# Four-layer graph network kernel: row sums of the layer norms from accumulated outputs, variances on ScalarE, the masked relation transposed through DRAM, engine orders rewritten

## The diff under test

- `l1_turn_rel` stays for group 0 alone. For the other 30 graphs VectorE transposes `rel` in 32x32 blocks into `SQ` (`rel_blocks`), one DMA spreads it to DRAM, four fetch it back into `SQ`, and ScalarE squares it from there. `l1_out` no longer waits for the norm (after group 0); the norm is needed by `l1_residual`.
- `bn_stats`, `memset` and `bn_aggr` are gone. The row sums come from `accum_out` of the instruction that makes the residual (the Y0 and YO residuals become two instructions of 256 columns each). GpSimd turns the sum into minus the mean (`center`), ScalarE makes two squares with `accum_out` per layer norm (`squares`), and GpSimd makes the scale and shift from these.
- The order of steps is rewritten on PE, ACT, DVE, POOL and SP, in the first turns, the loop and the last turns. TensorE's start has more `hold_clock` products (matmuls whose result is not used): 30+9+17+12+6+7+5+21+12 where there were 16+24+10.

```diff
@@ -954,6 +977,31 @@
                 for k in range(NT):
                     act.activation(o[:, k, :], src[:, k, :], ACT.Identity, bias=small[:, 3, k:k + 1],
                                    scale=small[:, 1, k:k + 1]).then_inc(ready, 1)
+
+            def square_sums(o, src, small, sums, which, ready):
+
+                for k in range(NT):
+                    last = act.activation(o[:, k, :], src[:, k, :], ACT.Square, bias=small[:, 2, k:k + 1],
+                                          scale=SQUARE_SHARE[which],
+                                          accum_out=sums[:, k, 1:2])
+                last.then_inc(ready, 1)
+
+            def squares(g, b, layer):
+                s = f[b]
+                if layer == 0:
+                    act.wait_ge(s["rstd0"], 4 * g + 1)
+                    once(act, s["y_ready"], 2 * g - 1)
+                    square_sums(X1[b], Y0[b], ln0[b], mv0[b], 0, s["mean0"])
+                elif layer == 1:
+                    act.wait_ge(s["rstd_ready"], 8 * g + 1)
+                    square_sums(X2[b], Y[b], ln[b], mv[b], 0, s["mean_ready"])
+                else:
+                    act.wait_ge(s["rstd_ready"], 8 * g + 5)
+                    square_sums(XB[b], Y[b], ln[b], mv[b], 1, s["mean_ready"])
+
+            def squares3(g, b):
+                act.wait_ge(h[b]["rstd3"], 4 * g + 1)
+                square_sums(XR[b], YO[b], ln3[b], mv3[b], 0, h[b]["mean3"])
...
             def l1_rel_hi(g, b):
                 s = f[b]
-                act.wait_ge(s["rel_masked"], g + 1)
+                act.wait_ge(s["rel_masked"], 1 if isinstance(g, int) and g == 0 else 2 * g)
                 copy(flat(yT[b][0]), flat(rel[b])).then_inc(s["rel_hi"], 1)
 
             def l1_norm(g, b):
                 s = f[b]
-                act.wait_ge(s["front_psum"], in_bank(g, "relT"))
+                if isinstance(g, int) and g == 0:
+                    act.wait_ge(s["front_psum"], in_bank(g, "relT"))
+                    turned = pF[b][:, :].rearrange("p (i n) -> p i n", i=NT)
+                else:
+                    act.wait_ge(s["rel_moved"], MOVES * g)
+                    turned = SQ[b]
                 for i in range(NT):
-                    act.activation(SQ[b][:, i, :], pF[b][:, i * N:i * N + N], ACT.Square,
+                    act.activation(SQ[b][:, i, :], turned[:, i, :], ACT.Square,
                                    accum_out=rn[b][:, i:i + 1]).then_inc(s["norm_ready"], 1)
...
-            def statistics(rows_of, count, sums, means, n, done):
-                for k in range(count):
-                    dve.bn_stats(sums[:, k, :], rows_of[:, k, :]).then_inc(done, 1)
-                dve.wait_ge(done, 2 * count * n + count)
-                dve.memset(scratch[:, 0:1], 0.0)
-                for k in range(count):
-                    dve.bn_aggr(means[:, k, :], sums[:, k, :]).then_inc(done, 1)
-
-            def stats0(g, b):
-                dve.wait_ge(f[b]["y0_ready"], g + 1)
-                statistics(Y0[b], NT, st0[b], mv0[b], g, f[b]["mean0"])
-
-            def stats(g, b, layer):
-                n = 2 * g + layer - 1
-                dve.wait_ge(f[b]["y_ready"], n + 1)
-                statistics(Y[b], NT, st[b], mv[b], n, f[b]["mean_ready"])
-
...
-                dve.scalar_tensor_tensor(flat(Y0[b]), flat(E[b]), -1.0, flat(X0[b]), ALU.add,
-                                         ALU.add).then_inc(s["y0_ready"], 1)
+                for k in range(NT):
+                    last = dve.scalar_tensor_tensor(Y0[b][:, k, :], E[b][:, k, :], -1.0, X0[b][:, k, :], ALU.add,
+                                                    ALU.add, accum_out=mv0[b][:, k, 0:1])
+                last.then_inc(s["y0_ready"], 1)
...
+            def rel_blocks(g, b):
+                s = f[b]
+                dve.wait_ge(s["rel_masked"], 2 * g)
+                dve.wait_ge(s["part_hi"], parted(g, "xT1"))
+                dve.transpose(blocks_by_target(SQ[b]), blocks(rel[b])).then_inc(s["rel_masked"], 1)
+
...
                     last = dve.scalar_tensor_tensor(Y[b][:, k, :], pF[b][:, k * D:k * D + D],
-                                                    rn[b][:, NT + k:NT + k + 1], X1[b][:, k, :], ALU.mult, ALU.add)
+                                                    rn[b][:, NT + k:NT + k + 1], X1[b][:, k, :], ALU.mult, ALU.add,
+                                                    accum_out=mv[b][:, k, 0:1])
...
                     last = dve.scalar_tensor_tensor(Y[b][:, k, :], pF[b][:, k * D:k * D + D],
-                                                    dinv[:, k:k + 1], XB[b][:, k, :], ALU.mult, ALU.add)
+                                                    dinv[:, k:k + 1], XB[b][:, k, :], ALU.mult, ALU.add,
+                                                    accum_out=mv[b][:, k, 0:1])
...
-                    dve.tensor_tensor(flat(YO[b]), flat(YO[b]), flat(XR[b]), ALU.add).then_inc(h[b]["yo_ready"], 1)
-                    return
-                dve.wait_ge(h[b]["state_psum"], in_state(g, 2, "hN"))
-                once(dve, h[b]["out_moved"], OUT_MOVES * g)
-                dve.tensor_tensor(flat(YO[b]), pA[b][:, :], flat(XR[b]), ALU.add).then_inc(h[b]["yo_ready"], 1)
-
-            def stats3(g, b):
-                dve.wait_ge(h[b]["yo_ready"], g + 1)
-                statistics(YO[b], NT, st3[b], mv3[b], g, h[b]["mean3"])
+                    rows = YO[b]
+                else:
+                    dve.wait_ge(h[b]["state_psum"], in_state(g, 2, "hN"))
+                    once(dve, h[b]["out_moved"], OUT_MOVES * g)
+                    rows = pA[b][:, :].rearrange("p (k d) -> p k d", k=NT)
+                for k in range(NT):
+                    last = dve.scalar_tensor_tensor(YO[b][:, k, :], rows[:, k, :], 1.0, XR[b][:, k, :], ALU.mult,
+                                                    ALU.add, accum_out=mv3[b][:, k, 0:1])
+                last.then_inc(h[b]["yo_ready"], 1)
...
+            def rel_out(g, b):
+
+                sp.wait_ge(f[b]["rel_masked"], 2 * g + 1)
+                spread(rel_kept[b], SQ[b], f[b]["rel_moved"])
+
+            def rel_regroup(g, b):
+
+                sp.wait_ge(f[b]["rel_moved"], MOVES * (g - 1) + SPREAD)
+                fetch(SQ[b], rel_kept[b], f[b]["rel_moved"])
...
             def l1_out(g, b):
                 s = f[b]
-                pe.wait_ge(s["norm_ready"], 2 * g + 2)
+                first(pe, g, s["norm_ready"], 2)
                 pe.wait_ge(s["rel_hi"], g + 1)
                 pe.wait_ge(s["rel_lo"], g + 1)
...
-            turn_wa(); l0_s2_rows(0, 0); turn_matrix("adjT"); l0_s2_rows(0, 1); turn_matrix("gqk")
-            turn_matrix("wv"); hold_clock(pF[1], 16); l0_turn(0, 0); l0_turn(0, 1); l0_attend(0, 0); turn_matrix("u3"); turn_matrix("w4")
-            l0_attend(0, 1); l0_project(0, 0); l0_project(0, 1); hold_clock_after("adjT", pA[0], 24); x1_to_T(0, 0); l0_s2_rows(1, 0); turn_flags()
-            l1_y(0, 0); hold_clock(pA[0], 10); l1_v(0, 0); turn_matrix("w34"); l0_s2_rows(1, 1); l1_relation(0, 0); x1_to_T(0, 1)
-            turn_matrix("w5"); l1_turn_rel(0, 0); l1_y(0, 1); l1_out(0, 0); turn_matrix("u5"); l1_v(0, 1)
-            l0_attend(1, 0); l1_relation(0, 1); l0_project(1, 0)
+            turn_wa(); hold_clock(pF[1], 30); l0_s2_rows(0, 0); turn_matrix("adjT"); hold_clock(pF[1], 9); l0_s2_rows(0, 1); turn_matrix("gqk")
+            turn_matrix("wv"); hold_clock(pF[1], 17); l0_turn(0, 0); hold_clock(pF[1], 12); l0_attend(0, 0); l0_turn(0, 1); turn_matrix("u3"); l0_project(0, 0)
+            hold_clock(pF[1], 6); l0_attend(0, 1); turn_flags(); turn_matrix("w4"); hold_clock_after("adjT", pA[0], 7); l0_project(0, 1); x1_to_T(0, 0); l0_s2_rows(1, 0)
+            turn_matrix("w34"); hold_clock_after_flag(5); l1_y(0, 0); hold_clock(pR[1], 21); l1_v(0, 0); hold_clock(pR[1], 12); l1_relation(0, 0); x1_to_T(0, 1); l0_s2_rows(1, 1)
+            l1_turn_rel(0, 0); turn_matrix("w5"); l1_y(0, 1); l1_out(0, 0); l1_v(0, 1); l0_attend(1, 0)
 
...
-            def shift_and_scale(small, means, e, factor, ready, done):
-
-                pool.tensor_tensor(small[:, 2, :], means[:, :, 0], minus_one[:, :], ALU.mult).then_inc(ready, 1)
-                pool.tensor_scalar(small[:, 0, :], means[:, :, 1], e, factor, ALU.add, ALU.mult).then_inc(ready, 1)
+            def minus_mean(small, sums, which, ready):
+
+                pool.tensor_tensor(small[:, 2:4, :], sums[:, :, 0].unsqueeze(1).broadcast_to([P, 2, NT]),
+                                   parts[:, which, :, :], ALU.mult).then_inc(ready, 1)
+
+            def shift_and_scale(small, sums, which, ready, done):
+
+                pool.tensor_tensor(small[:, 0, :], sums[:, :, 1], eps[:, which, :], ALU.add).then_inc(ready, 1)
                 pool.wait_ge(ready, done + 2)
                 pool.tensor_tensor(small[:, 1, :], small[:, 0, :], minus_half[:, :], ALU.pow).then_inc(ready, 1)
                 pool.wait_ge(ready, done + 3)
```

(138 more changed lines are left out.)

776 lines of the change are left out of this document (367 added, 409 removed).

## What the kernel has to compute

```python
def _layernorm(x, axis=-1, eps=1e-05):
    m = jnp.mean(x, axis=axis, keepdims=True)
    v = jnp.var(x, axis=axis, keepdims=True)
    return (x - m) / jnp.sqrt(v + eps)

def _L1_gnn_ref(neuron_states, adjacency, Wq, Wk, Wv):
    ...
    rel = jnp.einsum('bnd,bmd->bnm', q, k)
    rel = adjacency.T[None, :, :] * rel
    rel = rel / jnp.linalg.norm(rel, axis=2, keepdims=True)
    return jnp.einsum('bnm,bmd->bnd', rel, v)
...
x = _layernorm(x + L0(x, W, a, beta, adj))   # graph attention with softmax, then elu
x = _layernorm(x + L1(x, adj, Wq, Wk, Wv))   # the masked, normalised relation above
x = _layernorm(x + L2(x, adj, weight, bias)) # graph convolution
x = _layernorm(x + L3(x, adj, adj, ...))     # three steps of a gated recurrent update
```

## Baseline

| what | value |
|---|---|
| median of three runs | 1264.27 us (1260.34 to 1265.54) |
| profiled execution: time / span | 1261.35 us / 1259.5 us |
| PE busy | 1204.4 us (96%) |
| DVE busy | 1103.2 us (88%) |
| ACT busy | 878.4 us (70%) |
| POOL busy | 449.0 us (36%) |
| DMA queue of the kernel | 39.3% of 16 engines' span, 528208 packets |
| chain that ended last | PE 70%, DVE 16%, ACT 6%, issue 4%, DMA 3% |
| PE idle before the relation's transposes, until `rel` is masked | 1.3 us in all |
| a `spread` of x1 (256 KB) / one `fetch` of it (64 KB), issue to landing | 3.2 us / 2.4 us |

### Its profile

The page is one execution under the profiler, slowest core; times in us unless marked ns, Lnnn a source line. Parts: engine busy times, 40 slices in busy tenths (PEclk is TensorE's granted clock), DMA queues, the critical chain, the costliest instruction groups (busy, mean ns, idle before and its releaser), DMA issues.

```text
span 1259.5 us, 29245 instructions
## 1 busy us (share of the span) xinstructions
PE 1204.4 (96%) x10043; PEld 1186.4 (94%) x10043; DVE 1103.2 (88%) x2589; ACT 878.4 (70%) x1997; POOL 449.0 (36%) x714
## 2 busy tenths in 40 slices
PE   5889999999999999999999999999999999999986
PEld 4779999999999999999999999999999999999985
DVE  6888899988989999998999999999998999987765
ACT  4667767776776777777676777777677777776654
POOL 1333334233344334334443433343433334332311
PEclk9999999999999999999999999999999999999998
DMA  4213442425443434535343453534444253443230
GB/s 150 51 35 52 84 77 51 84 52 102 79 91 58 91 58 85 92 66 100 57 83 60 92 92 57 93 59 88 70 92 84 50 100 58 80 88 51 51 68 27
DMA packets 528261, 93.03 MB, mean 74 GB/s; under 512 B 504400, under 2 KB 523344, under 8 KB 528208
## 3 DMA queue, kind: packets, MB, share of 16 engines
q1 hardware_dynamic: 528208, 92.33, 39.3%
HBM read 44.05 MB, written 39.85 MB: 67 GB/s over the span
## 4 chain that ended last, share of the span: by engine, by line
PE 70%; DVE 16%; ACT 6%; issue 4%; DMA 3%; SPq 1%; POOL 0%; ACTq 0%; DVEq 0%; POOLq 0%
PE relation L443 18%; PE gates L443 14%; PE aggregate L443 12%; PE attention L443 7%; PE gates L632 6%; PE aggregate L661 5%; PE aggregate L668 3%; PE gates L639 3%; PE aggregate L462 2%; DVE hT L1528 2%; DVE E L1371 2%; DVE E L1357 2%; DVE rhs_lo L1329 1%; DMA x_kept<-hv 1%; DVE hv L1523 1%
## 5 line engine op out<-in xcount | busy, mean ns | idle before, releaser
L443 PE MATMUL gates<-aT_hi,w_hi 128*128 128x256 f32 x768 | 218.8, 285 | 3.1 <-DVE aT_lo L1329 2.9
L443 PE MATMUL gates<-aT_lo,w_hi 128*128 128x256 f32 x768 | 214.6, 279 | 0.0
L443 PE MATMUL gates<-aT_hi,w_lo 128*128 128x256 f32 x768 | 214.3, 279 | 0.0
L1779 POOL TENSOR_TENSOR ln<-mv,minus_one 128x2 f32<-128x2 f32 x128 | 45.3, 354 | 340.5 <-DVE mv L1338 338.0
L443 PEld LDWEIGHTS gates<-aT_hi,w_hi 128*128 128x128 f32 x768 | 144.5, 188 | 4.4 <-issue 3.0
L443 PEld LDWEIGHTS gates<-aT_lo,w_hi 128*128 128x128 f32 x768 | 144.5, 188 | 0.0
L443 PEld LDWEIGHTS gates<-aT_hi,w_lo 128*128 128x128 f32 x768 | 144.3, 188 | 0.0
L1039 ACT ACTIVATE tr<-gates,br 128x256 f32<-128x256 f32 x192 | 80.3, 472 | 43.9 <-PE gates L443 43.9
L1055 ACT ACTIVATE hv<-aggregate,bh 128x256 f32<-128x256 f32 x192 | 80.5, 474 | 41.1 <-PE aggregate L668 40.7
L443 PE MATMUL aggregate<-aT_hi,w_hi 128*128 128x256 f32 x384 | 107.7, 280 | 0.0
L443 PE MATMUL aggregate<-aT_lo,w_hi 128*128 128x256 f32 x384 | 107.3, 279 | 0.0
(11 more groups left out here) (210 smaller groups left out, 4582.6 us busy)
## 6 DMA issues: line engine op xcount, KB each, us to landing
X<-in_x_dram SPq DMA_DIRECT2D x32, 256.0 KB, 2.9
XR<-XH SPq DMA_DIRECT2D x32, 256.0 KB, 3.1
out_dram<-YO SPq DMA_DIRECT2D x32, 256.0 KB, 3.4
p_kept<-E SPq DMA_DIRECT2D x30, 256.0 KB, 3.3
E<-p_kept SPq DMA_DIRECT2D x120, 64.0 KB, 2.4
x_kept<-SQ SPq DMA_DIRECT2D x30, 256.0 KB, 3.2
rel<-x_kept SPq DMA_DIRECT2D x120, 64.0 KB, 2.4
x_kept<-hv SPq DMA_DIRECT2D x30, 256.0 KB, 3.3
```

The costliest lines, as they stand in the source:

```text
L443: mm = pe.matmul(o, l, r, start=start and j == 0, stop=stop and j == len(terms) - 1, skip_group_check=True)
L1779: pool.tensor_tensor(small[:, 2, :], means[:, :, 0], minus_one[:, :], ALU.mult).then_inc(ready, 1)
```

## Forecast, written ahead of the run

TensorE was taken to bound the kernel, busy 296.8 of 300 us in the loop. 1264 - 13 (transposes) - 2 (start) + 3 (end) - 2 (fewer waits) = 1250 us, range 1237 to 1266.

## Timing with the edit

The kernel now needs 2.2% more time.

The changed kernel takes 1292.32 us (median of 4 runs, 1288.3 to 1293.34) against 1264.9 us before on the same chip: 1.022 times as long, 95% interval 1.0201 to 1.024. It is 27 us slower; 14 us faster was forecast.

What follows compares the result with a forecast made beforehand.

Steps and rivals of the forecast that it cites:

- Transposes leave TensorE: 13 us off the path: In TensorE's loop: thirty sets of four transposes go, at about 0.44 us a set, taking 13 us off the path.
- VectorE loses 70 us, which is beside the path: On VectorE: `bn_stats` and aggregation go, block transposes and accumulator reads come, an estimated 70 us less, mostly beside the path.
- ScalarE gains 150 us and comes to 82% in the loop, but does not bound: On ScalarE: 256 squares at 382 ns with sum reads add about 150 us, to some 82%; waits grow, no bound.
- The longer norm chain costs about 3 us at the end, together with the trip: At the kernel's end: the relation's trip through DRAM and the longer norm chain cost about 3 us.
- Start 2 us better: At the start, with idle PE and a clock below full: more clock-holding products may save 2 us.
- The strongest way to the other side: In-order SyncE and fuller ScalarE deliver norms late, PE waits 1 us for each of 30 graphs: 1280 us; slower given 0.09.

## Afterwards

### Why the prediction was wrong

The forecast was 1250 us and faster; the kernel took 1292.32 us against 1264.9, 1.022 times as long.

**The main cause is that the variance of the layer norms moved to ScalarE.** Without the 256 squares (variance taken as one, all else as changed) the kernel took 1258.41 us, 0.9967 of the kernel before; with them it is 1.022: 2.5%, 32 us. With the squares made at the same places but waited for by nobody it took 1269.15 us (1.005). So about 21 us come from the wait of the norms for the squares and 10 us from the load on ScalarE. The new norms alone, in the old orders and with the relation transposed on TensorE, made the kernel 1317.76 us, 55 us slower, so that the cost does not need the new orders.

The orders cannot be judged by one number. With the relation on TensorE in all four, the kernel before is at 1262 us; the new norms in the old orders cost 55 us, the new orders with the old norms 80 us (1342.09 us), and both together 22 us (1284.12 us). So each part is bad in the other's surroundings: the new norms cost 55 us in the old orders and save 58 us in the new ones, where VectorE would otherwise be too full.

Point by point:

- *Transposes leave TensorE: 13 us off the path.* The price of a set of four (0.44 us) was read from transposes of the state; no run turned it into time. With new norms and new orders the kernel with the transposes back on TensorE took 1284.12 us (1.0178), that without them 1292.32 us (1.022). A turn of the loop took 76.00 us with them and 76.04 us without. Work taken from TensorE shortens the loop only while TensorE sets its length, and the same change had ended that. The relation's trip through DRAM costs a little instead: 0.4% here by the two ratios, 5 us, and 9 us between the two kernels with new orders and old norms (1342.09 and 1350.96 us), whose turns are as long with it (79.8 us) as without (79.9 us).
- *VectorE loses 70 us, which is beside the path.* It lost 60 us (1103.2 to 1043.2). In the old orders that was beside the path: with 1007.9 us of VectorE's work the kernel was 55 us slower. In the new orders it was not, as the 58 us between old and new norms show; there VectorE with its statistics is busy 267.3 of 300 us and a turn takes 79.9 us.
- *ScalarE gains 150 us and comes to 82% in the loop, but does not bound.* It gained 129.5 us and came to 245.56 of 300 us, 82%. This is the step that failed. The reasoning set an engine's load against the span and took an engine with 18% to spare for one that costs nothing. But a list is kept in order, and ScalarE writes the high part of every operand of TensorE, VectorE or GpSimd the low part behind it: each of the eight pairs of squares in a turn is 1.0 us in front of whatever stands behind it. With the new norms in the old orders that was the high part of the state (`hTs_hi`): TensorE waited for it 16 times in 600 us, 11.7 us in all, where it had been 8 times and 2.4 us, with ScalarE busy only 234.4 of 300 us. The new orders took this wait away (3 times, 1.0 us). In the changed kernel TensorE waits instead for low parts from VectorE, which itself waits for ScalarE: 4.9 us for `pt_lo`, as with unwaited squares (5.5 us), and 2.2 us for `aT_lo`. Without the squares neither wait is there. How these waits add up to the 10 and the 21 us was not followed further.
- *The longer norm chain costs about 3 us at the end, together with the trip.* It costs in every turn, though it is hardly longer. From the residual to the scale a norm took 5.0 us on average before (VectorE statistics, then GpSimd) and takes 5.4 us now (GpSimd, ScalarE, GpSimd). Before, this was hidden: in a norm of layer 0, taken from the middle of the loop, ScalarE took up the scale 2.9 us after it was ready. In the new orders ScalarE starts within 0.03 us of that scale, and VectorE waited 18.1 us in 600 for the normalised x1, where before it never did. In that norm 2.0 us now pass before the squares begin, behind two other steps of ScalarE, one of which itself waited 0.6 us for a DMA. Where the norms do not wait for the squares, the stretch is 3.9 us, and 21 of the 32 us are gone. That is measured against a norm without any variance, which is also shorter than the one before.
- *Start 2 us better.* The first five turns' worth, up to the loop's first relation mask, became 2.7 us longer (322.9 to 325.6 us). More clock-holding products did come with a better start: TensorE's busy time in the first 60 us rose from 39.73 to 46.49 us (the 69 products, at 0.12 us each, are all of that), at a granted clock of 1.00 instead of 0.94, and the first relation mask came at 47.6 us instead of 49.0. It was lost again behind that: from 60 to 120 us the granted clock was 0.91 where it had been 1.00, and the next group's mask came at 94.7 us instead of 92.3. Without the squares the loop's first mask came at 321.2 us, 1.7 us earlier than before. The part behind the tenth turn became 6.9 us longer.
- *The strongest way to the other side: PE waits 1 us for each graph, as norms come late, 1280 us.* This was what happened in kind; it was given a small chance because ScalarE's 82% looked harmless.

What stays open: without the squares the kernel is 0.3% faster than before, some 4 us, though TensorE has 13 us of transposes less. Most of the missing 9 us is lost in the loop. A turn took 74.20 us there and 74.29 before, where two sets of transposes at 0.44 us should have given 0.9: 8 us in ten turns. TensorE's one large wait in these turns is for the high part of `rh`, 8.4 us in 600, and it stands in every kernel with the new orders and in neither kernel with the old ones. That it costs the missing time is argued from the traces, as no run took it away. Nor was it found how much of the 80 us that the new orders cost with the old parts they still cost with the new ones.

### What to carry to other kernels

When TensorE is 99% busy in a loop and its operands pass through ScalarE and VectorE in fixed lists, the lists of these engines are as much the path as TensorE's: price a step moved onto one by what stands behind it, in every turn, and by whether somebody waits for its result, not by its share of the span. A chain of the same length can be free in one order and on the path in another. A saving on the busiest engine is worth its full price only if the same change leaves that engine the busiest one; look at the length of one turn with and without the saved work. Where each engine has a hand-made order, undo a part together with its order or do it alone in the old one; undoing both parts inside the new orders gave 80 us that belong to neither.

### What the runs showed of the hardware that was not expected

Some of VectorE's two-input instructions take 1.7 us instead of 0.69 in every turn. In the trace of the changed kernel, 40 such instructions (`xT_lo`, `keep` and `rh` once in a turn) took over 1.4 us, before 20 (mostly `hT`), and each of the 60 ran beside a 128x512 `TENSOR_TENSOR` of GpSimd. The timeline of the changed kernel (start, us, engine, line, operation):

```profile
651.16 1.53 POOL L1903 TENSOR_TENSOR XB<-X,bias_r 128x512 f32<-128x512 f32 x1
651.46 1.78 DVE L1577 SCALAR_TENSOR_TENSOR keep<-tz,hT 128x512 f32<-128x512 f32 x1
652.65 1.74 POOL L1824 TENSOR_TENSOR xs_lo<-X,xs_hi 128x512 fp32r<-128x512 f32 x1
653.16 1.78 DVE L1565 SCALAR_TENSOR_TENSOR rh<-tr,hT 128x512 f32<-128x512 f32 x1
654.86 0.68 DVE L1584 SCALAR_TENSOR_TENSOR hv<-tz,hv 128x512 f32<-128x512 f32 x1
```

`hv`, of the same form and with GpSimd idle, took 0.68 us. The slow `rh` is followed by ScalarE's `rhs_hi` and that by TensorE, whose longest wait in the loop after the change is for it:

```profile
PE aggregate L688 <- ACT rhs_hi L898: 9.5, 8, 1.2
```

The Trainium skill, page "SBUF — State Buffer", section "SBUF: two separate sides", says that VectorE and GpSimd share a pair of ports under an exclusive lock when VectorE's instruction has two SBUF inputs and GpSimd's reads SBUF, and that whichever starts first blocks the other. By that rule `keep` and `rh` would wait for the GpSimd instruction that started before them and then run, and the trace agrees for both: GpSimd's instructions end at 652.69 and 654.39, `keep` and `rh` at 653.24 and 654.94, 0.55 us later each time. VectorE's instructions with one input in PSUM kept their 0.7 us beside such GpSimd steps (25 of the mask of `rel` in the same trace). The kernel without squares has 39 of these and is still 0.3% faster than the kernel before, so they are not what made the change slow. But they fit what it did not gain: in each of the ten turns TensorE's wait for `rhs_hi`, 1.1 us there, stands behind an `rh` of 1.78 us, 1.1 us longer than usual, and in the kernel before no `rh` took over 1.4 us and TensorE has no such wait. Moving GpSimd's steps away from `rh` was not tried.

A layer norm's sum by `accum_out` is cheap on VectorE (0.08 us for the read of the accumulator behind a 0.42 us instruction) and less so on ScalarE (0.19 us behind 0.50 us, for 256 columns).
